# First inverse transform by parity halves, energy on GpSimd and absolute value on ScalarE in a state-space phase

## Chip, cores and metric

One core of one Trainium2 chip runs the whole program in one launch. The metric is the device time of the launch in microseconds (us). A turn, below, is what is done for one sequence in the steady part of the state-space phase.

## The reference, cut to what matters

The program is a stack of six blocks on 8 sequences of 256 tokens with 128 features, with feed-forward graphs, attention, two mixtures of experts and one state-space block. Only the last kind matters here. For each sequence (256 inner channels, 256 positions, 16 states):

```python
xz = einsum('bld,ed->bel', hidden_states, in_proj_w)
out   = mamba_branch(xz, ...)                    # selective scan, forward
out_b = mamba_branch(xz[:, :, ::-1], ...)        # and backward
x, z = split(xz, 2, axis=1)
xf = fftn(x, axes=(-2, -1))                      # over channels and positions
xc = conv_general_dilated(concat([xf.real, xf.imag]), fft_conv_w, (1,), [(2, 2)])
re, im = split(silu(xc + fft_conv_b), 2, axis=1)
x_out = ifftn(complex(re, im), axes=(-2, -1))
z_out = max(silu(z), axis=-1, keepdims=True)
v = abs(x_out * z_out)                           # complex magnitude
out_f = (v - mean(v)) / sqrt(var(v) + 1e-05)
y = out + out_b[:, :, ::-1] + out_f              # then the output projection
```

The Fourier transforms are products with cosine and sine matrices of size 256x256. The inverse over the channels is the part that is changed.

## The kernel before, in words

`mamba_phase` gives each engine one program, written out by hand; the engines meet by counting semaphores. `mamba_schedule` steps through the sequences with a pipeline of three: `f` is the sequence whose front part (projections, short convolution, delta) is computed, `m` the one in the middle (selective scan and frequency branch), `o` the one before, which is finished and added to the output. A step has eight slots, one for each unit of the scan: two directions with four groups of four states. Within an engine all work goes strictly in the order written.

- **VectorE**, `scan`: for each unit two products from the PSUM bank b (L1815), two scans of 1024 columns (L1822), two products with the PSUM bank c (L1827). After the units: `add_output` (L1887) in slot 6, `measure` in slot 7, the steps L1788 and L1793 at the end of slot 7, then, first in the next step, `energy` (L1832, re squared plus im squared), and in slot 0 `strengths` (the largest silu(z) L1837 and its magnitude zo L1840).
- **GpSimd**, `halve`: after a unit's L1827 it adds the four states to one, two instructions of 128x512 (L1942) and two of 128x256 (L1945). `parts` (L1959 to L1965) prepares the bf16 parts of B and C for the next sequence; it stands before `halve` in slots 4 and 6 (`BC_SLOTS`). `fetch` (L1951) copies the next input.
- **TensorE**: `spread` (L1538) fills banks b and c for a unit, `total` (L1550) adds a halved unit into y; the one for unit 6 of a sequence stands first in slot 0 of the next step, that for unit 7 in slot 1. `direct` (L1559) adds D times x, `project` makes the front products (L1443, L1450, L1464, L1471), `project_out` the output (L1575). `frequency` holds the frequency branch: the transform over positions (L1483), over channels (L1492), the convolution with five taps in nine pieces (L1503), the inverse over channels (L1513, slot 6), and over positions (L1522, slot 7). A float32 matmul of the program is two matmuls in the trace.
- **ScalarE**: `decay` (L1689, eight exponentials a unit, one unit ahead), copies of frequency results (L1698 before L1492, L1702 before L1503, silu L1708, L1714 into uk after the decay of unit 7, squares L1719), the front activations, and for `o` the square root L1730 first in a step, the scale by zo L1746, and the normalisation.

In slot 6 the inverse over channels is 2 halves of 4 matmuls, each with 512 moving columns (cosine and sine part of 256 positions):

```python
for c in range(XC_CH):
    last = nc.tensor.matmul(f_bank[(1 + kc) % 2][:, :], fs[:, c, kc * P:(kc + 1) * P], gi[:, c, :], ...)
```

The order on GpSimd and on ScalarE at the places that the change touches:

```python
for un in range(UNITS):                            # GpSimd
    if f and un in BC_SLOTS:
        parts(f, BC_SLOTS.index(un))
    if m:
        halve(m, un)
...
if o:                                              # ScalarE, first in a step
    act.wait_ge(s["sq2_sb"], o.b + 1)
    nc.scalar.activation(vv[:, :, :], vv[:, :, :], ACT.Sqrt).then_inc(s["v_sb"], 1)
```

## Time and profile before

| | |
|---|---|
| median of 3 runs | 2168.23 us (2166.3 to 2169.26) |
| the profiled execution: time, span | 2169.9 us, 2168.1 us |
| TensorE busy | 2026.5 us (93%) |
| VectorE busy | 1685.3 us (78%) |
| ScalarE busy | 1376.2 us (63%) |
| GpSimd busy | 1111.9 us (51%) |
| mean granted clock of TensorE | 0.964 |
| state-space phase, from the first to the last L1492 | 1422.8 to 2013.3 us |

Busy shares are means over phases with different limits; the state-space phase is the stretch from about 1380 to 2100 us, and what bounds it has to be read there. L12 is line 12 of the kernel. Names in the rows: PE is TensorE, PEld its weight loads, DVE VectorE, ACT ScalarE, POOL GpSimd. A row of a timeline with "x4" is four instructions that followed each other; consecutive instructions overlap a little, so distances between starts are used for what a block takes. In brackets stands the idle time before a row and whose result ended it.

### The profile page before, as it was taken

The numbers are of one execution on the slowest core, as the hardware profiler recorded it, in microseconds if no ns is written. First come the engines' busy times: TensorE is split into PE (matmuls) and PEld (weight loads), VectorE is DVE, ScalarE is ACT, GpSimd is POOL, SyncE is SP. The second block draws the span as 40 slices with busy tenths as digits, with TensorE's granted clock in tenths as the row PEclk, the third lists the DMA queues.
The fourth block names the chain that finished last, engine by engine and source line by source line (L and its number), as shares of the span: only waits on it lengthen the run. The fifth ranks groups of instructions, "written<-read, shape, count | busy, mean of one in ns | idle before, by whom it ended". The sixth has DMA issues, their size and how long they took to land. (4 is left out here: it accounts for less than half of the span.)

```text
span 2168.1 us, 40611 instructions
## 1 busy us (share of the span) xinstructions
PE 2026.5 (93%) x14620; PEld 1511.3 (70%) x14620; DVE 1685.3 (78%) x2918; ACT 1376.2 (63%) x2687; POOL 1111.9 (51%) x1509
## 2 busy tenths in 40 slices
PE   6999999986999996999999978799999999999879
PEld 5677777754888773777777745577877877877746
DVE  5777777766888875777777766489999999999984
ACT  1677777763777773677777653467586685685633
POOL 3655555613776764555555502345736647556423
PEclk8999999997999996999999998899999999999989
DMA  4656556630000003555565515000000000000000
GB/s 133 150 149 146 147 146 150 151 99 1 2 2 2 2 2 87 148 145 149 145 150 150 144 30 200 0 1 1 1 1 1 1 1 0 1 0 1 1 15 20
DMA packets 147750, 144.94 MB, mean 67 GB/s; under 512 B 14048, under 2 KB 106976, under 8 KB 146912
## 3 DMA queue, kind: packets, MB, share of 16 engines
q1 hardware_dynamic: 127968, 132.91, 22.6%
q10 hardware_dynamic: 19584, 9.44, 2.3%
q8 instruction: 118, 1.93, 0.4%
q14 instruction: 80, 0.66, 0.1%
HBM read 94.07 MB, written 38.80 MB: 61 GB/s over the span
## 5 line engine op out<-in xcount | busy, mean ns | idle before, releaser
L606 DVE TENSOR_REDUCE sb_f_mx<-ps_f_s 128x2 f32<-128x512 f32 x768 | 506.3, 686 | 215.7 <-PE ps_f_s L354 214.6
L530 ACT ACTIVATE sb_f_pt<-ps_f_t 128x1024 f32<-128x1024 f32 x384 | 382.0, 1023 | 113.6 <-issue 56.2
L1942 POOL TENSOR_TENSOR sb_mb_h<-sb_mb_h 128x512 f32<-128x512 f32 x128 | 164.6, 1307 | 305.9 <-DVE sb_mb_h L1827 304.8
L1822 DVE TENSOR_TENSOR_SCAN sb_mb_h<-sb_mb_da,sb_mb_h 128x1024 f32<-128x1024 f32 x128 | 304.4, 2417 | 5.4 <-ACT sb_mb_da L1689 5.4
L354 PE MATMUL ps_f_s<-sb_f_stack 96*128 96x256 bf16 x1536 | 287.7, 280 | 20.2 <-DMA sb_f_stack<-f_scr 12.6
L1503 PE MATMUL ps_mb_f<-sb_mb_fc,sb_mb_cw 128*128 128x256 f32 x1280 | 285.1, 379 | 4.3 <-ACT sb_mb_fc L1702 4.3
L1503 PEld LDWEIGHTS ps_mb_f<-sb_mb_fc,sb_mb_cw 128*128 128x128 f32 x1280 | 238.9, 190 | 38.0 <-ACT sb_mb_fc L1702 6.3
L371 PE MATMUL ps_f_t<-sb_f_stack 128*128 128x256 bf16 x1536 | 233.2, 274 | 4.5 <-ACT sb_f_pt L530 3.3
L1689 ACT ACTIVATE sb_mb_da<-sb_mb_dl,sb_mb_an 128x255 f32<-128x255 f32 x512 | 210.8, 495 | 31.2 <-DVE sb_mb_h L1822 30.7
L354 PEld LDWEIGHTS ps_f_s<-sb_f_stack 96*128 96x128 bf16 x1536 | 140.9, 99 | 108.3 <-issue 43.0
L427 PE MATMUL ps_f_a<-sb_f_pt,sb_f_v 128*32 128x256 f32 x3072 | 187.7, 385 | 1.6 <-ACT sb_f_v L579 1.6
L371 PEld LDWEIGHTS ps_f_t<-sb_f_stack 128*128 128x128 bf16 x1536 | 143.6, 97 | 34.9 <-ACT sb_f_pt L530 5.6
L1815 DVE TENSOR_TENSOR sb_mb_h<-ps_mb_b,sb_mb_dx 128x1024 f32<-128x1024 f32 x128 | 149.9, 1211 | 4.5 <-PE ps_mb_b L1538 4.5
L1827 DVE TENSOR_TENSOR sb_mb_h<-sb_mb_h,ps_mb_c 128x1024 f32<-128x1024 f32 x128 | 148.6, 1200 | 1.5 <-PE ps_mb_c L1538 1.5
L1016 POOL TENSOR_SCALAR sb_at_pr<-sb_at_pr,sb_at_rinv 128x256 f32<-128x256 f32 x128 | 115.9, 922 | 60.1 <-DVE sb_at_rinv L939 60.1
L711 POOL CAST sb_f_parts<-sb_f_qf 128x512 bf16<-128x512 f32 x96 | 60.5, 630 | 162.0 <-ACT sb_f_qf L557 162.0
L427 PEld LDWEIGHTS ps_f_a<-sb_f_pt,sb_f_v 128*32 128x32 f32 x3072 | 91.6, 111 | 73.3 <-issue 25.4
L694 POOL TENSOR_SCALAR sb_f_nmx<-sb_f_mx 128x16 f32<-128x16 f32 x96 | 36.4, 379 | 196.7 <-DVE sb_f_mx L606 196.5
L1056 ACT ACTIVATE sb_at_pr<-ps_at_sc,sb_at_nmx 128x256 f32<-128x256 f32 x256 | 118.1, 482 | 5.4 <-DVE sb_at_nmx L933 3.5
L1945 POOL TENSOR_TENSOR sb_mb_h<-sb_mb_h 128x256 f32<-128x256 f32 x128 | 118.2, 946 | 0.0
L715 POOL TENSOR_TENSOR sb_f_r<-sb_f_qf,sb_f_parts 128x512 f32<-128x512 f32 x96 | 113.7, 1185 | 7.7
L720 POOL TENSOR_TENSOR sb_f_parts<-sb_f_r,sb_f_parts 128x512 bf16<-128x512 f32 x96 | 111.8, 1165 | 7.7
(250 smaller groups left out, 4145.0 us busy)
## 6 DMA issues: line engine op xcount, KB each, us to landing
f_scr<-sb_f_parts SPq DMA_DIRECT2D x96, 384.0 KB, 2.7
sb_f_stack<-f_scr SPq DMA_DIRECT2D x192, 192.0 KB, 3.1
sb_f_stack<-f_scr SPq DMA_DIRECT2D x192, 128.0 KB, 3.1
sb_f_stack<-f_scr SPq DMA_DIRECT2D x192, 64.0 KB, 3.3
sb_f_stack<-sb_f_mrow ACTq DMA_DIRECT2D x96, 96.0 KB
sb_mb_cw<-in_cw SPq DMA_DIRECT2D x1, 5120.0 KB, 20.0
sb_prep_wn<-in_wn SPq DMA_DIRECT2D x6, 512.0 KB, 7.5
sb_m_w<-in_w SPq DMA_DIRECT2D x6, 256.0 KB, 3.2
```

The source lines that it names most:

```text
L354: last = nc.tensor.matmul(s_bank[j % 2][:, h, :], stack[0:ROWS, a.n % STACKS, 0, g * GROUP + pair * 2 + h, half * P:(half + 1) * P], stack ...
L371: last = nc.tensor.matmul(t_bank[i % 2][:, h, :], stack[:, e.n % STACKS, 1, g * GROUP + h, half * P:(half + 1) * P], stack[:, e.n % STACKS ...
L427: last = nc.tensor.matmul(act_bank[h * SLOT:(h + 1) * SLOT, g * N:(g + 1) * N], v[:, u.two, half, g * GROUP + h, :], pt[:, u.two, g, half, ...
L530: nc.scalar.activation(pt[:, e.two, g, half, :, :], t_bank[i % 2][:, :, :], ACT.Exp).then_inc(s["pt_sb"], 1)
L606: nc.vector.tensor_reduce(mx[:, a.two, half, head:head + 2], s_bank[j % 2][:, :, :], AX.X, ALU.max)\
L1503: last = nc.tensor.matmul(f_bank[(1 + oc // 2) % 2][:, (oc % 2) * N:(oc % 2 + 1) * N], cw[:, ic, tap, oc * P:(oc + 1) * P], fc[:, ic, tap: ...
L1689: last = nc.scalar.activation(da[:, un % 2, c, i, 1:N], dl[:, m.parity, r, c, 1:N], ACT.Exp, scale=an[:, r, c, n:n + 1])
L1815: nc.vector.tensor_tensor(hb[:, c, :, :], b_bank[:, :, :], dx[:, m.parity, r, c:c + 1, :].broadcast_to([P, SG, N]), ALU.mult)\
L1822: nc.vector.tensor_tensor_scan(flat, da[:, un % 2, c, :, :].rearrange("p i n -> p (i n)"), flat, 0.0, ALU.mult, ALU.add).then_inc(s["scan_ ...
L1827: nc.vector.tensor_tensor(hb[:, c, :, :], hb[:, c, :, :], c_bank[:, :, :], ALU.mult).then_inc(s["hc_sb"], 1)
L1942: nc.gpsimd.tensor_tensor(hb[:, c, 0:2, :], hb[:, c, 0:2, :], hb[:, c, 2:4, :], ALU.add).then_inc(s["half_sb"], 1)
L1945: nc.gpsimd.tensor_tensor(hb[:, c, 0, :], hb[:, c, 0, :], hb[:, c, 1, :], ALU.add).then_inc(s["hs_sb"], 1)
```

## The change

The inverse over channels uses that its matrix, split into even and odd frequencies, gives both halves of the positions from one product each: the even and the odd part are computed for half of the columns (TensorE, now all in slot 6, first half), copied to the buffer `fc`, and GpSimd makes the sum and the difference (`meet`) into `uk`. The stationary operand takes every second row (`kc::2`). The host orders the frequencies by parity. `meet` stands on GpSimd ahead of `parts` and `halve` of slot 6. `direct` for the second direction moves from slot 7 to slot 6. `energy` goes from VectorE to GpSimd, first in the step, and zo from VectorE to an Abs on ScalarE in slot 0.

```diff
 TensorE, frequency
-                elif slot == 6:
-                    kc = half
-                    if kc == 0:
-                        pe.wait_ge(s["f_sb"], seen + 4)
-                    for c in range(XC_CH):
-                        last = nc.tensor.matmul(f_bank[(1 + kc) % 2][:, :], fs[:, c, kc * P:(kc + 1) * P], gi[:, c, :],
-                                                start=c == 0, stop=c == XC_CH - 1)
-                    if kc == 1:
-                        last.then_inc(s["f_ps"], 1)
+                elif slot == 6 and half == 0:
+                    pe.wait_ge(s["f_sb"], seen + 4)
+                    for kc in range(2):
+                        for odd in range(2):
+                            for ri in range(2):
+                                c = 2 * ri + odd
+                                last = nc.tensor.matmul(f_bank[kc][:, odd * N:(odd + 1) * N], fs[:, c, kc::2],
+                                                        gi[:, c, :].rearrange("p (t a n) -> p t a n", t=2, a=2)[:, :, 0, :],
+                                                        start=ri == 0, stop=ri == 1)
+                    last.then_inc(s["f_ps"], 1)
                 elif slot == 7 and half == 1:
-                    pe.wait_ge(s["f_sb"], seen + 5)
+                    pe.wait_ge(s["uk_sb"], m.b + 1)
...
                     if m and slot == 6:
                         total(m, slot - 2)
                         direct(m, 0)
+                        direct(m, 1)
                         spread(m, slot, 1)
...
-                    if m and slot == 7:
-                        direct(m, 1)
 ScalarE
                 elif slot == 1:
+                    since(act, "uk_sb", m.b)
...
                     for kc in range(2):
-                        last = nc.scalar.activation(uk[:, kc, :], f_bank[(1 + kc) % 2][:, :], ACT.Copy)
+                        last = nc.scalar.activation(fc[:, 2 * kc:2 * kc + 2, PAD:PAD + N],
+                                                    f_bank[kc][:, :].rearrange("p (c n) -> p c n", c=2), ACT.Copy)
...
                     if o and slot == 0:
+                        act.wait_ge(s["zmax"], o.b + 1)
+                        nc.scalar.activation(zo[:, :], zm[:, :], ACT.Abs).then_inc(s["zo_sb"], 1)
                         act.wait_ge(s["zo_sb"], o.b + 1)
 VectorE
-            def energy(o):
-
-                dve.wait_ge(s["f_sb"], FREQ * (o.b + 1))
-                nc.vector.scalar_tensor_tensor(vv[:, :, :], sq[:, :, 0:N], 1.0, sq[:, :, N:2 * N], ALU.mult, ALU.add).then_inc(s["sq2_sb"], 1)
-
             def strengths(o):
...
+                since(dve, "zo_sb", n - 1)
                 nc.vector.tensor_reduce(zm[:, :], sz[:, o.parity, :, :], AX.X, ALU.max).then_inc(s["zmax"], 1)
-                dve.wait_ge(s["zmax"], n)
-                since(dve, "vz_sb", n - 1)
-                nc.vector.scalar_tensor_tensor(zo[:, :], zm[:, :], -1.0, zm[:, :], ALU.mult, ALU.max).then_inc(s["zo_sb"], 1)
...
-                if o:
-                    energy(o)
 GpSimd
+            def meet(m):
+
+                pool.wait_ge(s["f_sb"], m.b * FREQ + 5)
+                v = uk[:, :, :].rearrange("p k (t a n) -> p k t a n", t=2, a=2)
+                eo = fc[:, :, PAD:PAD + N].rearrange("p (k e) (t n) -> p k e t n", k=2, t=2)
+                nc.gpsimd.tensor_tensor(v[:, :, :, 0, :], eo[:, :, 0, :, :], eo[:, :, 1, :, :], ALU.add)
+                nc.gpsimd.tensor_tensor(v[:, :, :, 1, :], eo[:, :, 0, :, :], eo[:, :, 1, :, :], ALU.subtract).then_inc(s["uk_sb"], 1)
+
+            def energy(o):
+
+                pool.wait_ge(s["f_sb"], FREQ * (o.b + 1))
+                since(pool, "yt_sb", o.b)
+                nc.gpsimd.tensor_tensor(vv[:, :, :], sq[:, :, 0:N], sq[:, :, N:2 * N], ALU.add).then_inc(s["sq2_sb"], 1)
...
             def step(f, m, o):
+                if o:
+                    energy(o)
                 for un in range(UNITS):
+                    if m and un == UNITS - 2:
+                        meet(m)
                     if f and un in BC_SLOTS:
                         parts(f, BC_SLOTS.index(un))
 layout (host)
+    parity = np.concatenate([np.arange(r * 2 * P + a, (r + 1) * 2 * P, 2) for r in range(2) for a in range(2)])
...
-        "gi": rows(inverse).astype(f),
+        "gi": rows(inverse[parity]).astype(f),
```

The convolution's output channels `cw` and its bias `cb` are ordered by `parity` in the same way.

## Rows read from the trace of the kernel before

**Rows 1.** Table by stretches, one turn; columns: stretch, length, busy (instructions), PEclk, DMA

```profile
1674.21:1758.98 84.77, 83.66 (x384) 65.02 (x385) 83.01 (x67) 58.44 (x112) 49.66 (x41) 1.00 0.00 1
```

**Rows 2.** List of waits, same turn: microseconds in total, times, longest

```profile
PE ps_mb_f L1503 <- ACT sb_mb_fc L1702: 0.4, 1, 0.4
```

**Rows 3.** Timeline of TensorE: start, length (us), engine, line, operation

```profile
1647.74 7.03 PE L1513 MATMUL ps_mb_f<-sb_mb_gi,sb_mb_yk 128*128 128x512 f32 x16
...
1658.97 7.03 PE L1522 MATMUL ps_mb_f<-sb_mb_gi,sb_mb_uk 128*128 128x512 f32 x16
1665.84 0.60 PE L1538 MATMUL ps_mb_b<-sb_mb_bc,sb_mb_sel 128*128 128x256 bf16 x4
1666.27 1.03 PE L1550 MATMUL ps_mb_y<-sb_mb_h,sb_ident 128*128 128x256 f32 x4
...
1667.58 1.88 PE L1483 MATMUL ps_mb_f<-sb_mb_fa,sb_mb_ny 128*128 128x512 f32 x4
1669.30 3.62 PE L1443 MATMUL ps_mb_w<-sb_mb_xb,sb_mb_wc 128*128 128x256 f32 x16
...
1674.21 3.72 PE L1492 MATMUL ps_mb_f<-sb_mb_yk,sb_mb_gm 128*128 128x256 f32 x16 [0.49 <-ACT sb_mb_yk L1698]
```

**Rows 4.** Timeline of ScalarE, same stretch

```profile
1649.38 3.29 ACT L1689 ACTIVATE sb_mb_da<-sb_mb_dl,sb_mb_an 128x255 f32<-128x255 f32 x8
1654.81 1.08 ACT L1714 ACTIVATE sb_mb_uk<-ps_mb_f 128x512 f32<-128x512 f32 x2 [2.13 <-PE ps_mb_f L1513]
...
1673.04 0.63 ACT L1730 ACTIVATE sb_mb_vv<-sb_mb_vv 128x512 f32<-128x512 f32 x1
```

**Rows 5.** Timeline of VectorE, same stretch

```profile
1646.91 5.39 DVE L1822 TENSOR_TENSOR_SCAN sb_mb_h<-sb_mb_da,sb_mb_h 128x1024 f32<-128x1024 f32 x2
...
1656.14 0.42 DVE L1887 TENSOR_TENSOR sb_x<-sb_x,ps_mb_w 128x256 f32<-128x256 f32 x1 [1.59 <-PE ps_mb_w L1575]
...
1658.74 4.47 DVE L1822 TENSOR_TENSOR_SCAN sb_mb_h<-sb_mb_da,sb_mb_h 128x1024 f32<-128x1024 f32 x2
...
1665.98 2.00 DVE L1788 SCALAR_TENSOR_TENSOR sb_mb_dl<-sb_mb_dl,sb_mb_e 128x1024 f32<-128x1024 f32 x1
...
1669.57 1.22 DVE L1832 SCALAR_TENSOR_TENSOR sb_mb_vv<-sb_mb_uk 128x512 f32<-128x512 f32 x1
1670.71 2.34 DVE L1815 TENSOR_TENSOR sb_mb_h<-ps_mb_b,sb_mb_dx 128x1024 f32<-128x1024 f32 x2
...
1680.31 0.84 DVE L1840 SCALAR_TENSOR_TENSOR sb_mb_zo<-sb_mb_zm 128x2 f32<-128x2 f32 x1
```

**Rows 6.** Timeline of GpSimd, same stretch

```profile
1647.51 2.65 POOL L1959 TENSOR_TENSOR sb_mb_bcr<-sb_mb_bcf,sb_mb_bc 128x256 f32<-128x256 f32 x1
...
1653.03 0.66 POOL L1965 TENSOR_TENSOR sb_mb_bc<-sb_mb_bcr,sb_mb_bct 32x256 bf16<-32x256 f32 x1
...
1664.40 2.50 POOL L1942 TENSOR_TENSOR sb_mb_h<-sb_mb_h 128x512 f32<-128x512 f32 x2 [6.75 <-DVE sb_mb_h L1827]
1666.86 3.38 POOL L1945 TENSOR_TENSOR sb_mb_h<-sb_mb_h 128x256 f32<-128x256 f32 x2
```

**Rows 7.** Single lines: shortest/median/longest in ns, first and last start

```profile
L1945 POOL TENSOR_TENSOR sb_mb_h<-sb_mb_h x128: 715/732/2722, 1422.8 to 2089.4; 128x256 f32<-128x256 f32 x128
...
L1959 POOL TENSOR_TENSOR sb_mb_bcr<-sb_mb_bcf,sb_mb_bc x16: 667/2652/2667, 1393.8 to 1986.6; 128x256 f32<-128x256 f32 x16
...
L1961 POOL CAST sb_mb_bct<-sb_mb_bcr x16: 391/2272/2276, 1394.5 to 1989.3; 32x256 bf16<-32x256 f32 x16
...
L1513 PEld LDWEIGHTS ps_mb_f<-sb_mb_gi,sb_mb_yk x128: 189/190/193, 1479.4 to 2074.6; 128*128 128x128 f32 x128
```

**Rows 8.** Table by stretches and timeline of TensorE around its gap at 2008.5

```profile
2012.00:2018.00 6.00, 5.33 (x18) 4.19 (x19) 6.00 (x5) 5.80 (x12) 0.30 (x1) 0.72 0.01 3
...
2012.18 0.61 PE L1538 MATMUL ps_mb_b<-sb_mb_bc,sb_mb_sel 128*128 128x256 bf16 x4 [3.65 <-DVE sb_mb_h L1815]
2013.29 5.41 PE L1492 MATMUL ps_mb_f<-sb_mb_yk,sb_mb_gm 128*128 128x256 f32 x16 [0.49 <-ACT sb_mb_yk L1698]
```

More of the change, by code:

```diff
@@ L1409, in mamba_phase @@
                  "b_ps", "c_ps", "da_sb", "dbu_sb", "scan_sb", "hc_sb", "half_sb", "hs_sb", "y_ps", "ym_sb", "dd_sb", "dd_ps",
-                 "f_ps", "f_sb", "sq2_sb", "v_sb", "vz_sb", "st_sb", "mv_sb", "sd_sb", "rs_sb", "nm_sb", "vn_sb", "yt_sb", "o_ps", "x_sb"]
+                 "f_ps", "f_sb", "uk_sb", "sq2_sb", "v_sb", "vz_sb", "st_sb", "mv_sb", "sd_sb", "rs_sb", "nm_sb", "vn_sb", "yt_sb", "o_ps", "x_sb"]
         s = {n: k.sem(f"mb_{n}", ctx) for n in names}
@@ L2071, in layout @@
         "gm": rows(np.concatenate([cos2, -sin2, sin2], 1)).reshape(P, DC, 3, CH_I).astype(f),
-        "gi": rows(inverse).astype(f),
-        "cw": m["fft_conv_w"].transpose(1, 2, 0).reshape(XC_CH, P, FREQ_TAPS, 2 * CH_I).transpose(1, 0, 2, 3),
-        "cb": a["L1_attn_fft_conv_b"].reshape(XC_CH, P).T,
+        "gi": rows(inverse[parity]).astype(f),
+        "cw": m["fft_conv_w"][parity].transpose(1, 2, 0).reshape(XC_CH, P, FREQ_TAPS, 2 * CH_I).transpose(1, 0, 2, 3),
+        "cb": a["L1_attn_fft_conv_b"][parity].reshape(XC_CH, P).T,
         "gate_w": a["L1_ffn_gate_w"],
```

## The prediction

> **What bounds the kernel now.** I read the table by stretches first, with one stretch for one turn of the state-space phase: from the start of one sequence's channel transform (L1492) to the next one's. Seven such turns follow each other; the five in the middle last 84.77 us each, and the reader is to see TensorE and VectorE both busy for 83 of them at a granted clock of 1.00, ScalarE for 58 and GpSimd for 50 [rows 1]. So neither bound engine leaves room for a stall, and relief of one alone gains little. The list of waits then says how TensorE loses its last microsecond: 0.4 us before L1503 for ScalarE's copy L1702 [rows 2], and the timeline shows 0.5 us before L1492 for L1698 [rows 3]. Last I read the timelines of the four engines around the second half of a turn (the inverse transforms, units 6 and 7, and the hand-over to the next sequence), because every edit but one acts there [rows 3 to 6].
>
> Two things in them carry the argument. **The order on GpSimd:** after halving unit 5 it goes through `parts` at once, from 1647.51, and is through with halving unit 6 long before TensorE wants it at 1666.27. **GpSimd and VectorE exclude each other** when VectorE reads two SBUF tensors (scan, steps, energy, zo). A 128x256 subtract on GpSimd has a minimum of 0.667 us and a median of 2.652; L1945 a median of 0.732 and a maximum of 2.722 [rows 7]. The scan pair that meets `parts` takes 5.39 us against 4.47 undisturbed [rows 5]. Each such instruction waits for the whole one of the other engine, and they alternate.
>
> **The change, part by part**, in the profile's clock of this turn.
>
> 1. First inverse transform. L1513 has 16 machine matmuls of 512 columns; 16 of that form take 1665.84-1658.97 = 6.87 us, 0.43 each [rows 3]. After the change there are 16 of 256 columns, half of it: 3.44 us (L1443, 16 of 256 columns, takes 3.62 with its last one's tail). TensorE has 3.43 us less to do. `direct` r=1 moves ahead of it: 4 matmuls of 256 columns as in total(7), which takes 1667.58-1666.27 less a spread of 0.43 (1666.27-1665.84), 0.87 us. So L1513 starts at 1647.74+0.87 = 1648.61 and ends at 1652.05; the same 0.87 drops out of slot 7. The stationary operand is now read with a step of two. No row has that. A load lasts 0.19 us and hides beside a matmul's 0.215 [rows 7]; it can stay so (0), or take twice as long, and then the block takes 16x0.38 = 6.1 us and the copies come 2.2 us later. I take 0, by the row of these same loads, and keep 2.2 for the range. The Trainium skill (SBUF — State Buffer, section "Door 1: The DMA port swizzle") says that fp32 can be strided up to four elements with no penalty; by that the sum stands as I take it, by the other end it is 2.2 us a turn more, and no row here shows it.
>
> 2. The copies. ScalarE is in its decay block until 1649.38+3.29 = 1652.67, and only then copies (1.08 us for two) [rows 4]. The copies end at 1653.8 instead of 1655.9: of the 3.43 us saved, less 0.87, 2.1 arrive.
>
> 3. `meet` on GpSimd, two adds of 512 elements. L1942 has that form: 2.50 for two [rows 6]; at worst each waits for a scan, +2.2. They begin as VectorE starts PSUM-fed work, so I take 2.5: uk is complete at 1656.35. Between L1513 and L1522 TensorE has now 1658.97-1647.74-6.87 = 4.36 us of other work (spread, out-projection, total(5), `direct`, L1450, spread), without `direct` 3.49; so it is done at 1655.5 and waits 0.9 for uk. L1522 then runs 1656.45 to 1663.3, the next spread to 1663.75.
>
> 4. What queues behind `meet`. GpSimd is in order, and `meet` stands before `parts` and before halving unit 6. It now idles from 1647.5 to 1653.85, where it did `parts`. `parts` begins at 1656.35 just as VectorE's scans of unit 7 do (VectorE no longer idles 1.59 us before L1887 but starts it at 1653.6), the same meeting as before, so it takes the same 6.19 us (1647.51 to 1653.70 [rows 6]), to 1662.55. Halving unit 6 then falls on the steps L1788 and L1793, as halving unit 7 did: that took 1664.40 to 1666.86+3.38, 5.84 us [rows 6]. It ends at 1668.5. TensorE's total(6) stands first in the next slot and needs it at 1663.75: **a wait of 4.8 us**, and everything on TensorE is queued behind it.
>
> 5. Energy. Halving unit 7 starts at 1668.5 and meets the scans of unit 0, which want to start at about 1670.2 (the steps end at 1667.9, the L1815 pair takes 2.3): two L1942 to 1671.0, scan 2.2 (half of 4.47), L1945 0.65, scan 2.2, L1945 0.65, to 1676.7. Energy is queued behind it: 1.27, to 1678.0. On VectorE it was done at 1670.8 [rows 5]. ScalarE's square root L1730 waits for it, with L1698, the silu L1639 and the decay of unit 1 queued behind. L1730 at 1678.05 and then 1.17 us as before [rows 4] give L1492 a start at 1679.25. TensorE, from 1668.6, has total 0.87, spread 0.43, L1483 1.72, L1443 3.46 and spread 0.43 = 6.9 us, to 1675.5, and **waits 3.75 us**. Before, L1492 started at 1674.21.
>
> 6. VectorE loses energy (start to start 1.14 us [rows 5]) and zo (0.76 net). It is not what ends a turn after the change, so I count them at nothing; its delay of unit 0's scan by GpSimd is inside step 5. Were the waits of steps 4 and 5 not there, TensorE would set the turn at 81.3 us and VectorE, at 84.77 less its idle 1.6 and these 1.9, would lie at the same length. The Trainium skill (Perfetto Trace Analysis, "Optimizing Scalar/DVE Operations") warns that work moved between these two engines might not help, as they share a read port; by it, too, these 1.9 us give nothing.
>
> 7. Abs on ScalarE, two elements a partition: between nothing and half of L1714's pair, 0.54 [rows 4], before L1702 and so L1503; against it goes ScalarE's wait for VectorE's zo, which ended at 1681.15 [rows 5]. Taken as zero. The host's reordering costs no device time.
>
> 8. Clock. After a gap of 3.65 us on TensorE the granted clock averaged 0.72 over 6 us, and the block L1492 took 5.41 us instead of 3.72 [rows 3, 8]: 1.7 lost. After the wait of step 4 such a stretch only eats into the wait of step 5; after that of step 5 it costs at most 1.7-0.4, since L1503 waits for ScalarE. I take 0.6 a turn between 0 and 1.3.
>
> **Sum.** A middle turn goes from 84.77 to 84.77+1679.25-1674.21 = 89.8: +5.0. Six of them +30.2; the first, with no out-projection and no earlier sequence, +5.9; after the last L1492 VectorE is 2 us ahead but energy comes later, +0.6; clock 7x0.6 = 4.2. Together +41 us. The profiled execution took 2169.9 us (span 2168.1), 1.7 over the median of the runs, so 2211 for it and **2209 for the median**.
>
> **Rivals.**
> - *GpSimd keeps up (faster).* Place: halving unit 6. With every instruction at its minimum [rows 7], `parts` takes 0.67+0.39+0.39+0.66 and the gaps, 2.3 us, and a halving 2.50+2x0.72, 3.9, done at 1662.7, before TensorE's 1663.75; energy by 1667. The turn is then TensorE's, 81.3 us: seven times -3.5 is -24.6, **2144**. It decides at 7.4 us from `meet` to the end of the halving; I get 12.1. For it: GpSimd is idle for 35 of 84.77 us [rows 1]. Against: the rows above, where each of these instructions doubles beside a scan.
> - *Slower still.* The second `meet` add loses to the scan of unit 7, or the stepped loads double: +2.2 a turn, **2226**. The first decides if the adds start 1 us later or take over 2.2 each.
> - *Less slow.* L1945 gets ahead of unit 0's scan, which it misses by 0.8 us: -2.2 a turn, **2194**.
> - *It cancels*, 2168: only if the first rival holds at half its size.
>
> **How the numbers follow.** Forecast 0.60; keeps up 0.12; slower still 0.13; less slow 0.12; cancels 0.03. Within 0.2% (4.3 us) is what a measurement cannot tell from no change. Faster 0.12, same 0.03, slower 0.85. The range takes in the less slow and the still slower case with the clock at its ends: 2186 to 2230, leaving out the two that need GpSimd to keep up.
>
> **What would show it.** Right: turns of about 90 us; TensorE waiting on GpSimd L1945-to-be at total(6) for 4 to 5 us and on ScalarE before the channel transform for 3 to 4 us, once a turn; ScalarE waiting for the energy; `parts` of the second branch 9 us later against L1513; VectorE idle several us a turn before its unit 1 scan, for the decay; the L1513 block at 3.4 us. Wrong: total(6) without a wait; turns under 85 us; the stepped loads as TensorE's bound; `meet` instructions at over 2 us.

## The result, and the profile after

| | before | after |
|---|---|---|
| median of 4 runs each, us | 2167.68 (2166.3 to 2169.26) | 2199.03 (2197.62 to 2200.71) |
| profiled execution, us (span) | 2169.9 (2168.1) | 2200.7 (2198.7) |
| mean granted clock of TensorE | 0.964 | 0.957 |
| first L1698, us into the span | 1418.11 | 1420.49 |
| seven turns, L1698 to L1698, us | 86.31, 84.39, five of 84.77 | 91.01, 88.85, 88.85, 89.03, three of 88.84 |
| their sum | 594.55 | 624.25 |
| last L1698 to the end | 155.42 | 153.97 |

The ratio is 1.014 (1.0128 to 1.0153): 31 us slower, where 41 were forecast; 2199.03 us stand against a forecast of 2209 in a range of 2186 to 2230. The 30.6 us between the spans are the turns' +29.7, +2.4 ahead of the first L1698 and -1.45 behind the last one.

Line numbers from about L1500 on have moved: the block over channels L1513 is now L1514, over positions L1522 is L1523, total L1550 is L1551, spread L1538 is L1539; halving L1942 and L1945 are L1937 and L1940, `parts` L1959 to L1965 are L1968 to L1974, energy L1832 is L1954, the square root L1730 is L1732, the copies L1714 are L1715. The two adds of `meet` are L1947 and L1948.

First the table by stretches, for 6.8 us in which the granted clock was low and for the whole turn that follows them (columns as in [rows 1]: stretch, length, busy of TensorE, its weight loads, VectorE, ScalarE, GpSimd, granted clock, DMA):

```profile
1677.80:1684.60 6.80, 4.97 (x12) 2.93 (x13) 6.76 (x5) 4.14 (x9) 6.80 (x5) 0.53 0.00 0
1689.82:1778.67 88.85, 82.72 (x384) 66.14 (x384) 82.50 (x65) 57.98 (x112) 57.22 (x45) 0.96 0.00 1
```

Beside [rows 1] the turn (second line) is 4.08 us longer, and TensorE and VectorE now both idle 6 us in it; neither is full any more. GpSimd's busy time rose from 49.66 to 57.22 us, ScalarE's is the same within 0.5 us. A turn that got longer while no engine is full is made of waits on each other. The list of waits over the phase names them (total us, times, longest):

```profile
POOL sb_mb_uk L1947 <- ACT sb_mb_fc L1715: 59.3, 8, 8.0
...
ACT sb_mb_vv L1732 <- POOL sb_mb_vv L1954: 51.3, 8, 6.9
...
PE ps_mb_y L1551 <- POOL sb_mb_h L1940: 35.7, 8, 4.7
...
PE ps_mb_f L1492 <- ACT sb_mb_yk L1698: 10.4, 7, 4.8
...
PE ps_mb_f L1523 <- POOL sb_mb_uk L1948: 4.9, 7, 1.5
```

GpSimd waits up to 8 us a time for the copies, ScalarE 6.9 for the energy, TensorE 4.7 for a halved state. Before, the wait for the halved state stood once in the phase, with 3.3 us, and L1492's seven waits came to 3.8 us; here 4.8 of its 10.4 are the last turn's, behind which no sequence follows. The timeline of TensorE in the turn that answers to [rows 3]:

```profile
1659.99 3.62 PE L1514 MATMUL ps_mb_f<-sb_mb_gi,sb_mb_yk 128*128 128x256 f32 x16
...
1667.68 7.13 PE L1523 MATMUL ps_mb_f<-sb_mb_gi,sb_mb_uk 128*128 128x512 f32 x16 [0.57 <-POOL sb_mb_uk L1948]
1674.65 0.60 PE L1539 MATMUL ps_mb_b<-sb_mb_bc,sb_mb_sel 128*128 128x256 bf16 x4
1679.63 2.07 PE L1551 MATMUL ps_mb_y<-sb_mb_h,sb_ident 128*128 128x256 f32 x4 [4.38 <-POOL sb_mb_h L1940]
1681.50 1.06 PE L1539 MATMUL ps_mb_c<-sb_mb_bc,sb_mb_sel 128*128 128x256 bf16 x4
1682.36 2.82 PE L1483 MATMUL ps_mb_f<-sb_mb_fa,sb_mb_ny 128*128 128x512 f32 x4
1685.02 3.62 PE L1443 MATMUL ps_mb_w<-sb_mb_xb,sb_mb_wc 128*128 128x256 f32 x16
...
1689.82 3.72 PE L1492 MATMUL ps_mb_f<-sb_mb_yk,sb_mb_gm 128*128 128x256 f32 x16 [0.75 <-ACT sb_mb_yk L1698]
```

and GpSimd in the same stretch:

```profile
1665.11 1.28 POOL L1947 TENSOR_TENSOR sb_mb_uk<-sb_mb_fc 128x512 f32<-128x512 f32 x1 [7.96 <-ACT sb_mb_fc L1715]
1666.35 1.28 POOL L1948 TENSOR_TENSOR sb_mb_uk<-sb_mb_fc 128x512 f32<-128x512 f32 x1
1667.59 0.67 POOL L1968 TENSOR_TENSOR sb_mb_bcr<-sb_mb_bcf,sb_mb_bc 128x256 f32<-128x256 f32 x1
...
1673.01 0.67 POOL L1974 TENSOR_TENSOR sb_mb_bc<-sb_mb_bcr,sb_mb_bct 32x256 bf16<-32x256 f32 x1
1673.75 2.49 POOL L1937 TENSOR_TENSOR sb_mb_h<-sb_mb_h 128x512 f32<-128x512 f32 x2
1676.21 3.37 POOL L1940 TENSOR_TENSOR sb_mb_h<-sb_mb_h 128x256 f32<-128x256 f32 x2
1679.54 2.50 POOL L1937 TENSOR_TENSOR sb_mb_h<-sb_mb_h 128x512 f32<-128x512 f32 x2
1682.00 5.39 POOL L1940 TENSOR_TENSOR sb_mb_h<-sb_mb_h 128x256 f32<-128x256 f32 x2
1687.35 1.27 POOL L1954 TENSOR_TENSOR sb_mb_vv<-sb_mb_uk 128x512 f32<-128x512 f32 x1
```

ScalarE there:

```profile
1663.99 1.05 ACT L1715 ACTIVATE sb_mb_fc<-ps_mb_f 128x512 f32<-128x512 f32 x2
...
1688.65 0.63 ACT L1732 ACTIVATE sb_mb_vv<-sb_mb_vv 128x512 f32<-128x512 f32 x1 [6.69 <-POOL sb_mb_vv L1954]
```

The reader is to see one order. GpSimd takes its first `meet` add at 1665.11, as the copies end at 1665.04; before, it did `parts` in that idle time [rows 6]. `parts` starts at 1667.59, in the same moment as unit 7's scan, and takes 6.1 us; halving of unit 6 follows at 1673.75 and ends at 1679.58; total(6), L1551, starts at 1679.63 after 4.38 us of nothing. Then halving 7, 7.8 us long beside unit 0's scan, then the energy, and 30 ns behind it ScalarE's square root, for which it had idled 6.69 us.

The changed block itself did what was meant: 16 matmuls in 3.62 us at L1514 instead of 7.03. The turn is longer by what stands in GpSimd's queue behind it.

### The profile page after: what moved, and what is told of

The parts are those of the page before. It is cut to its first block and busy times, and to the rows that moved or that the text cites. A ratio compares the mean times of both kernels' runs of the same rounds, so it can differ in the third digit from the quotient of the medians.

```text
span 2198.7 us, 40634 instructions
## 1 busy us (share of the span) xinstructions
PE 2008.2 (91%) x14620; PEld 1514.4 (69%) x14620; DVE 1680.7 (76%) x2902; ACT 1374.7 (63%) x2695; POOL 1169.9 (53%) x1533
## 5 line engine op out<-in xcount | busy, mean ns | idle before, releaser
L1826 DVE TENSOR_TENSOR_SCAN sb_mb_h<-sb_mb_da,sb_mb_h 128x1024 f32<-128x1024 f32 x128 | 315.6, 2505 | 35.8 <-ACT sb_mb_da L1689 35.8
L354 PE MATMUL ps_f_s<-sb_f_stack 96*128 96x256 bf16 x1536 | 286.4, 279 | 22.0 <-DMA sb_f_stack<-f_scr 13.9
L1937 POOL TENSOR_TENSOR sb_mb_h<-sb_mb_h 128x512 f32<-128x512 f32 x128 | 166.5, 1322 | 216.4 <-DVE sb_mb_h L1831 215.3
L1940 POOL TENSOR_TENSOR sb_mb_h<-sb_mb_h 128x256 f32<-128x256 f32 x128 | 144.9, 1153 | 0.0
## 6 DMA issues: line engine op xcount, KB each, us to landing
sb_mb_cw<-in_cw SPq DMA_DIRECT2D x1, 5120.0 KB, 19.6
```

What stands on the lines that cost most here:

```text
L354: last = nc.tensor.matmul(s_bank[j % 2][:, h, :], stack[0:ROWS, a.n % STACKS, 0, g * GROUP + pair * 2 + h, half * P:(half + 1) * P], stack ...
L1826: nc.vector.tensor_tensor_scan(flat, da[:, un % 2, c, :, :].rearrange("p i n -> p (i n)"), flat, 0.0, ALU.mult, ALU.add).then_inc(s["scan_ ...
L1937: nc.gpsimd.tensor_tensor(hb[:, c, 0:2, :], hb[:, c, 0:2, :], hb[:, c, 2:4, :], ALU.add).then_inc(s["half_sb"], 1)
L1940: nc.gpsimd.tensor_tensor(hb[:, c, 0, :], hb[:, c, 0, :], hb[:, c, 1, :], ALU.add).then_inc(s["hs_sb"], 1)
```

## The experiments

Ten kernels ran, each timed in several rounds beside the kernel before. Medians of before in the three groups that were timed together: 2168.43 (runs 1 to 4), 2170.0 (5 to 8), 2169.15 (9 and 10). Ratios are to these.

**1. Order alone.** The changed kernel with two statements of GpSimd exchanged.

```diff
                 for un in range(UNITS):
-                    if m and un == UNITS - 2:
-                        meet(m)
                     if f and un in BC_SLOTS:
                         parts(f, BC_SLOTS.index(un))
+                    if m and un == UNITS - 2:
+                        meet(m)
```

> The changed kernel with one swap on GpSimd: in slot 6 parts stands ahead of meet, halving of unit 6 behind both. Theory 1 (the order on GpSimd: the wait inside meet holds up parts and two halvings): meet starts at the same place against L1514, halving unit 6 is done about 3.5 us sooner, the wait of total(6) falls from 4.4 to about 1 us, a turn to 83.5 to 84.5 us (88.85 in the changed kernel, 84.77 before), the time to 2160 to 2168. Theory 2 (the longer way ScalarE, GpSimd, TensorE to uk is what costs): uk is as late as in the changed kernel, so about 2199. Theory 3 (GpSimd's added load, with the exclusion against VectorE, wherever it stands): the same instructions run, so 2195 to 2199.

2160.29 us, ratio 0.9962 (0.995 to 0.9974): 39 us faster than the changed kernel, 8 faster than before, and what theory 1 gave. Six of its turns last 82.8 us, the first 87.4. GpSimd:

```profile
1725.91 2.67 POOL L1968 TENSOR_TENSOR sb_mb_bcr<-sb_mb_bcf,sb_mb_bc 128x256 f32<-128x256 f32 x1
...
1731.45 0.66 POOL L1974 TENSOR_TENSOR sb_mb_bc<-sb_mb_bcr,sb_mb_bct 32x256 bf16<-32x256 f32 x1
1733.03 1.28 POOL L1947 TENSOR_TENSOR sb_mb_uk<-sb_mb_fc 128x512 f32<-128x512 f32 x1 [0.91 <-ACT sb_mb_fc L1715]
...
1735.50 6.54 POOL L1937 TENSOR_TENSOR sb_mb_h<-sb_mb_h 128x512 f32<-128x512 f32 x2
1742.01 1.41 POOL L1940 TENSOR_TENSOR sb_mb_h<-sb_mb_h 128x256 f32<-128x256 f32 x2
...
1749.19 1.26 POOL L1954 TENSOR_TENSOR sb_mb_vv<-sb_mb_uk 128x512 f32<-128x512 f32 x1
```

and TensorE:

```profile
1735.60 7.13 PE L1523 MATMUL ps_mb_f<-sb_mb_gi,sb_mb_uk 128*128 128x512 f32 x16 [0.61 <-POOL sb_mb_uk L1948]
...
1743.47 1.13 PE L1551 MATMUL ps_mb_y<-sb_mb_h,sb_ident 128*128 128x256 f32 x4 [0.30 <-POOL sb_mb_h L1940]
...
1751.65 1.56 PE L1492 MATMUL ps_mb_f<-sb_mb_yk,sb_mb_gm 128*128 128x256 f32 x6 [0.65 <-ACT sb_mb_yk L1698]
```

`parts` is back in the idle time, though each of its first two instructions still meets a scan (2.67 us, 2.27); `meet` starts as soon as the copies are there; the halving of unit 6, 6.54 and 1.41 us, is twice held by a scan and even so costs TensorE only 0.30. uk comes at the same distance from L1514 as in the changed kernel (wait 0.61 against 0.57). So the longer way from L1514 to uk, which was the rival theory, costs 0.6 us a turn and not four.

What bounds this kernel is VectorE. One turn of it, and one of run 3 below, which moves the energy but has no `meet` (columns as in [rows 1]):

```profile
1668.82:1751.65 82.83, 80.80 (x385) 64.93 (x385) 82.66 (x65) 58.26 (x113) 57.41 (x44) 1.00 0.00 1
```

```profile
1670.57:1755.20 84.63, 83.48 (x385) 65.01 (x385) 81.10 (x66) 58.26 (x113) 50.88 (x42) 1.00 0.00 1
```

VectorE idles 0.17 us of the 82.83 and TensorE 2.0. For the same instructions VectorE is busy 82.66 us here and 81.10 in run 3, where GpSimd is busy 6.5 us less. I put the difference down to `meet` and what it sets off: the added load has a price after all, 1.6 us of VectorE's time a turn, which shows once the order is mended.

**2. Energy back on VectorE**, everything else as changed (`meet` keeps a wait for it, since it writes uk, which energy reads).

```diff
 VectorE
+                if o:
+                    energy(o)
 GpSimd
                 pool.wait_ge(s["f_sb"], m.b * FREQ + 5)
+                since(pool, "sq2_sb", m.b)
...
-                if o:
-                    energy(o)
```

> The changed kernel with energy back on VectorE ahead of its unit 0; meet and Abs stay. Theory 1: total(6) waits 4.4 us as in the changed kernel; only the 0.75 us before L1492 and some 0.3 us before L1503 go, a turn is about 87.8 us, the time about 2192; VectorE's idle 4.6 us before the scan of unit 1 goes and gains nothing. Rival (the late energy, with ScalarE behind it, is the main cost): a turn near 85 us, 2170 to 2175. Theory 3 (load): one of three added instructions gone, about 2189.

2183.56 us, 1.007 (1.0058 to 1.0081). All three numbers were missed: taking the energy back is worth 15.4 us of the 31, about twice what I had written. TensorE still waits for the halving (34.7 us in 8 waits, against 35.7), so that part is as described; L1492 waits no more, but for 0.25 us once. The profiled execution is the slowest of the six, 2188.56 us. Its turns are uneven, from 86.5 to 88.1, and the clock sorts them. The third turn and the fourth (columns as in [rows 1]):

```profile
1596.12:1682.83 86.71, 81.75 (x385) 66.00 (x384) 81.72 (x66) 58.26 (x113) 55.11 (x43) 0.98 0.00 1
1682.83:1770.54 87.71, 82.78 (x385) 66.42 (x384) 84.07 (x67) 58.25 (x113) 57.44 (x45) 0.96 0.00 1
```

Behind the gap at total(6), 4.4 us long in both, the granted clock was low for 3.4 us in the third and for 6.8 in the fourth. The four turns with 6.8 us of it last 87.6 to 88.1, as theory 1 had it (87.8); the three with 3.4 last 86.5 to 86.7. In the changed kernel this difference does not show, since L1492 waits there anyway.

**3. The small parts alone**, with the old transform: energy on GpSimd, Abs on ScalarE.

```diff
 ScalarE
                     act.wait_ge(s["f_ps"], seen + 5)
+                    since(act, "sq2_sb", m.b)
...
+                        nc.scalar.activation(zo[:, :], zm[:, :], ACT.Abs).then_inc(s["zo_sb"], 1)
 VectorE
-                if o:
-                    energy(o)
 GpSimd
+                if o:
+                    energy(o)
```

> The kernel before with only energy on GpSimd and the absolute value on ScalarE; the inverse transform as before, no meet. Theory 1: halving unit 7 ends at its old place and energy behind it is done before ScalarE's table load for the square root, so nothing waits; VectorE has 1.9 us a turn less and TensorE sets the turn: 84.6 to 84.8 us, 2165 to 2169, same as before. Theory 3 (load and exclusion): 1 to 2 us a turn, 2175 to 2182. A theory in which VectorE bounds the kernel before: 82.9 us a turn, 2154.

2166.28 us, 0.9993 (0.9984 to 1.0001), turns of 84.63: no difference, as expected. Moving the energy and the Abs, together, neither costs nor gives anything that could be told as long as GpSimd's queue is not held up.

**4. `meet` on VectorE**, ahead of add_output in slot 6.

```diff
 VectorE
                         scan(m, slot)
+                    if m and slot == UNITS - 2:
+                        meet(m)
                     if o:
 GpSimd
-                    if m and un == UNITS - 2:
-                        meet(m)
```

> The changed kernel with the sum and the difference on VectorE, in slot 6 after the scan of unit 6 and ahead of L1884, where VectorE idles 1.3 us; energy stays on GpSimd. Theory 1: GpSimd runs parts and the halvings as before the change, total(6) does not wait, TensorE has its 3.4 us; VectorE comes near it as bound: a turn of 82.5 to 83.5 us, 2151 to 2160, faster than before. Theory 2 (the way to uk): uk is only about 1.5 us sooner than in the changed kernel, a turn near 87 us, 2188.

2173.83 us, 1.0027 (1.0017 to 1.0037). A miss: I had expected 2151 to 2160. The timeline of TensorE says which queue I had overlooked:

```profile
1739.41 1.76 PE L1450 MATMUL ps_mb_w<-sb_mb_xb,sb_mb_win 128*128 128x256 f32 x4 [2.11 <-DVE sb_x L1893]
```

L1450 writes into the PSUM bank w, out of which add_output (L1893 there) reads the output projection. The bank is free when add_output is done, and add_output now stands behind `meet` on VectorE. It is the same mistake on another engine.

**5. Runs 1 and 2 together**: `parts` ahead of `meet`, and energy on VectorE; the edits are those two.

> The kernel of e1 (parts ahead of meet) with energy back on VectorE. In e1 the energy was done 0.05 us before ScalarE's table load for the square root, so on GpSimd it costs nothing there. Theory 1: taking it back gains nothing and gives VectorE 1.1 us more ahead of unit 0, for which TensorE's spread of unit 1 waits already: a turn of 83.3 to 84 us (82.8 in e1), 2162 to 2168. Rival (energy on GpSimd costs wherever meet stands, as e2 gained 15 us): 2145 to 2150.

2166.2 us, 0.9985 (0.9976 to 0.9995), as theory 1 gave, turns mostly 83.8 to 84.4. With `parts` first, GpSimd is the better place for the energy, by 1 us a turn (run 1 has 82.8), which fits the full VectorE of run 1; with `parts` last it was the worse one, by 15 us over the kernel. The same edit has two signs, by what stands ahead of it in the queue.

**6. `meet` on VectorE behind add_output**, the rest as in run 4.

```diff
 VectorE
                             add_output(o)
-                        elif slot == OUT_SLOT + 1:
+                    if m and slot == UNITS - 2:
+                        meet(m)
+                    if o:
+                        if slot == OUT_SLOT + 1:
                             measure(o)
```

> The kernel of e4 (meet on VectorE) with meet behind add_output instead of ahead of it. In e4 TensorE stood 2.1 us before L1450 for add_output (L1893), which was queued behind meet, and then ran L1523 at a lower clock (7.68 us for 16). Theory 1: this wait and the low clock go, total(6) does not wait, a turn of 82 to 83.4 us, 2152 to 2162. Rival (VectorE is too full for the two adds, wherever they stand): a turn of 85 us as in e4, 2172.

2170.72 us, 1.0009 (0.9999 to 1.0019), turns of 84.1 to 85.0: a miss again. L1450's wait is gone, but TensorE has small waits all along now (L1840 is here the second add of `meet`):

```profile
1737.02 7.13 PE L1523 MATMUL ps_mb_f<-sb_mb_gi,sb_mb_uk 128*128 128x512 f32 x16 [1.02 <-DVE sb_mb_uk L1840]
...
1746.00 0.60 PE L1539 MATMUL ps_mb_c<-sb_mb_bc,sb_mb_sel 128*128 128x256 bf16 x4 [0.54 <-DVE sb_mb_h L1831]
...
1752.50 0.61 PE L1539 MATMUL ps_mb_b<-sb_mb_bc,sb_mb_sel 128*128 128x256 bf16 x4 [0.72 <-DVE sb_mb_h L1819]
1754.20 5.41 PE L1492 MATMUL ps_mb_f<-sb_mb_yk,sb_mb_gm 128*128 128x256 f32 x16 [1.09 <-ACT sb_mb_yk L1698]
```

Three of them wait for VectorE, and the fourth for ScalarE, whose decay waited for VectorE's steps (11.6 us in 7 waits); L1492 then ran partly at half clock. GpSimd's halving meets the two adds of `meet` in both runs: from the first add's start to the next instruction's it is 2.68 us here and 2.30 in run 4. VectorE, the second full engine of [rows 1], is then what bounds a turn: in the second to fourth turn, of 84.1 to 84.4 us, it idles 0.2 to 0.6 us, TensorE 3.4 to 3.7.

**7. The wait alone.** The kernel before, with no work added, moved or removed: GpSimd only waits at the place of `meet` for the same copies.

```diff
                 for un in range(UNITS):
+                    if m and un == UNITS - 2:
+                        pool.wait_ge(s["f_sb"], m.b * FREQ + 5)
                     if f and un in BC_SLOTS:
```

> The kernel before with one line more: GpSimd waits in slot 6, ahead of parts, for ScalarE's copies L1714, as meet makes it wait; no work is added or moved. Theory 1 (the wait's place in the order is what costs): parts begins at the copies' end, halving unit 6 falls on the scans of unit 7, total(6) waits about 0.6 us and VectorE is 2 us later with the steps, so that spread of unit 1 and L1492 come 1 to 3 us later: a turn of 85.5 to 87.5 us, 2174 to 2188. Theory 3 (load): nothing added, 2168.

2184.02 us, 1.0066 (1.0054 to 1.0078): **one wait, and no instruction more, costs 14 us**, 13.0 of them in the turns, within what theory 1 gave (2174 to 2188). GpSimd:

```profile
1745.80 0.67 POOL L1959 TENSOR_TENSOR sb_mb_bcr<-sb_mb_bcf,sb_mb_bc 128x256 f32<-128x256 f32 x1 [8.44 <-ACT sb_mb_uk L1714]
...
1748.20 4.48 POOL L1942 TENSOR_TENSOR sb_mb_h<-sb_mb_h 128x512 f32<-128x512 f32 x2
```

VectorE:

```profile
1748.57 6.26 DVE L1822 TENSOR_TENSOR_SCAN sb_mb_h<-sb_mb_da,sb_mb_h 128x1024 f32<-128x1024 f32 x2
```

TensorE:

```profile
1764.73 0.61 PE L1538 MATMUL ps_mb_b<-sb_mb_bc,sb_mb_sel 128*128 128x256 bf16 x4 [1.75 <-DVE sb_mb_h L1815]
```

The wait ends at 1745.80. `parts` is short, 2.3 us, but then the halving runs against unit 7's scans: its first pair takes 4.48 us instead of 2.50, the scans 6.26 instead of 4.47 [rows 5]. The delay reaches TensorE at a spread, which waits 1.75 us for VectorE's products; four of the turns last 86.57 us, 1.8 more than before. So the load of `meet` and energy is not needed to make the kernel slower, since this kernel has neither. It adds to it: the wait alone costs 14 us, and the swap of run 1, with that load in the queue, is worth 39.

**8. Run 1 with the last sequence's energy on VectorE**, where no turn follows that could hide it.

```diff
 VectorE
+                if o and o.b == B - 1:
+                    energy(o)
 GpSimd
-                if o:
+                if o and o.b < B - 1:
                     energy(o)
```

> The kernel of e1 with the energy of the last sequence alone on VectorE. Seven turns stay as in e1 (82.8 us). In e1 the stretch from the last L1698 to the end took 158.6 us against 155.4 before, with TensorE waiting 6.3 us for the last join and the clock low after it. Theory 1: the late energy behind the halving of unit 7 makes that, and the tail falls by 2 to 4 us: 2156 to 2159. Rival (the tail is longer for another reason): 2160.

2159.91 us, 0.9955 (0.9942 to 0.9967). In the profile the stretch behind the last L1698 is 2.3 us shorter than in run 1 (156.23 against 158.57), but the two times cannot be told apart.

**9. A longer `meet`**: one more add of 512 elements ahead of its two, in the changed kernel. It writes to vv, which is overwritten later. (`meet` is L1948 to L1951 in this kernel, `parts` L1972 to L1978.)

```diff
+                since(pool, "yt_sb", m.b)
+                nc.gpsimd.tensor_tensor(vv[:, :, :].rearrange("p k (t n) -> p k t n", t=2),
+                                        eo[:, :, 0, :, :], eo[:, :, 1, :, :], ALU.add).then_inc(s["more_sb"], 1)
                 nc.gpsimd.tensor_tensor(v[:, :, :, 0, :], eo[:, :, 0, :, :], eo[:, :, 1, :, :], ALU.add)
...
                 pool.wait_ge(s["f_sb"], FREQ * (o.b + 1))
+                pool.wait_ge(s["more_sb"], o.b + 1)
```

> The changed kernel with one more add of 512 elements in meet, its result into a buffer that is free then: 1.25 us more on GpSimd between the copies and uk. Theory 1 (from the copies on, a turn is one chain through meet, parts, two halvings, energy and the square root, without slack): a turn grows by at least 1.25 us, and by up to 3.5 if the last add loses to the scan of unit 7, which wants to start within 0.1 us of it: 2208 to 2223. Rival (GpSimd has slack, as it idles 40% of the turn; the waits come from elsewhere): less than 3 us in all, 2199 to 2202.

2197.44 us (2191 to 2201), 1.0117 (1.0093 to 1.014): no slower than the changed kernel, against my theory's 2208 and more. GpSimd:

```profile
1752.08 3.33 POOL L1951 TENSOR_TENSOR sb_mb_uk<-sb_mb_fc 128x512 f32<-128x512 f32 x1
1755.38 2.65 POOL L1972 TENSOR_TENSOR sb_mb_bcr<-sb_mb_bcf,sb_mb_bc 128x256 f32<-128x256 f32 x1
...
1768.01 3.40 POOL L1940 TENSOR_TENSOR sb_mb_h<-sb_mb_h 128x256 f32<-128x256 f32 x2
```

TensorE:

```profile
1755.47 7.13 PE L1523 MATMUL ps_mb_f<-sb_mb_gi,sb_mb_uk 128*128 128x512 f32 x16 [3.87 <-POOL sb_mb_uk L1951]
...
1765.64 1.13 PE L1551 MATMUL ps_mb_y<-sb_mb_h,sb_ident 128*128 128x256 f32 x4 [2.60 <-POOL sb_mb_h L1940]
...
1775.82 3.72 PE L1492 MATMUL ps_mb_f<-sb_mb_yk,sb_mb_gm 128*128 128x256 f32 x16 [3.00 <-ACT sb_mb_yk L1698]
```

The third add now meets unit 7's scan and takes 3.33 us, and TensorE waits 3.87 us for uk. But that pushed `parts` and the halvings to other places among the scans: `parts` takes 4.3 us instead of 6.1, halving 7's second part 3.40 instead of 5.39, and total(6) waits 2.60 instead of 4.38. The turn shown is one of the long ones, 90.4 us, with 9.5 us in these three waits against 5.7 in the changed kernel; in four of the seven turns total(6) does not wait at all. Behind the first turn, of 91.8, they run from 86.8 to 90.4, and the seven sum to 623.6 us against 624.3, in a profiled execution (2201.49 us) that is the slowest of the four. So the length of this chain is not a sum of durations that shifts with its start; it depends on which instruction meets which scan.

**10. Halving first.** The changed kernel, with `parts` of slot 6 behind the halving.

```diff
                     if f and un in BC_SLOTS:
-                        parts(f, BC_SLOTS.index(un))
+                        if un != UNITS - 2:
+                            parts(f, BC_SLOTS.index(un))
                     if m:
                         halve(m, un)
+                    if f and un == UNITS - 2:
+                        parts(f, 1)
```

> The changed kernel with parts of slot 6 behind the halving of unit 6 instead of ahead of it; meet stays first. Theory 1: the delay moves to another reader. total(6) no longer waits over 1.5 us, but the B and C parts are ready 3 to 5 us after TensorE's spread for the next sequence's unit 0 (after L1523) wants them: a turn of 86.5 to 88.5 us, 2182 to 2197. Rival (only total(6) and the energy are urgent, parts have time): a turn of 83 to 84 us, 2160 to 2168.

2189.43 us, 1.0086 (1.007 to 1.0103), as theory 1 gave. TensorE:

```profile
1759.06 1.04 PE L1539 MATMUL ps_mb_b<-sb_mb_bc,sb_mb_sel 128*128 128x256 bf16 x4 [4.79 <-POOL sb_mb_bc L1974]
```

The wait has left total(6) and stands now, with 4.79 us, at the spread, which needs what `parts` writes (32.9 us in 7 waits). Of the two that stand behind the wait, it is the later one that TensorE waits for.

Taken together: runs 1, 7 and 10 show the place of the wait in GpSimd's queue as the cause; run 1 rules out the longer way to uk, and runs 1 and 3, which carry the load or part of it and are no slower than before, rule out GpSimd's load by itself. What stands behind the wait makes it dearer: 14 us with the old work, 39 with `meet` and energy.

## Why the prediction was right and wrong

**Direction and the main mechanism**, the queue behind `meet` and the wait at total(6), were right; the second wait, before L1492, was mostly not there, and the clock term not at all. Distances from the start of L1514, forecast and measured: copies done 5.2 and 5.05 us; uk complete 7.7 and 7.6; L1523 starts 7.8 and 7.7; halving 6 begins 13.9 and 13.8, ends 19.9 and 19.6; energy done 29.4 and 28.6; L1492 starts 30.6 and 29.8. Step 4's wait at total(6) was forecast 4.8, measured 4.38. The range held the time.

**By its steps.**

**Step 1** held. 16 matmuls of 256 columns take 3.62 us, as L1443's do, with the stepped stationary operand. Its loads:

```profile
L1514 PEld LDWEIGHTS ps_mb_f<-sb_mb_gi,sb_mb_yk x128: 195/196/197, 1482.1 to 2100.2; 128*128 128x128 f32 x128
```

They are 6 ns longer than in [rows 7], and hidden. The Trainium skill (SBUF — State Buffer, section "Door 1: The DMA port swizzle") has fp32 strided this far for free, and in the time the trace agrees; the bound of 2.2 us was not needed.

**Steps 2 and 3** held: the adds took 1.28 us each and slipped in ahead of the scan, the second ending (1667.63) as the scan was issued (1667.59). The margin was no larger than the 1 us that the prediction gave it: in run 9, 1.25 us later, the last add lost to the scan. Step 3's wait was 0.57, not 0.9.

**Step 4** held, with the wait 0.4 shorter. `parts` stood 7.8 us later against the block than before; the sign named 9 us, the prediction's own times give 8.0.

**Step 5 was mis-sized in two ways.** The chain to L1492 was 0.8 us shorter than worked out, from several pieces of 0.1 to 0.4 (copies, `parts`, both halvings), so a middle turn grew by 4.08 and not 5.04: over seven turns 29.7 and not 36.1. That is the larger part of the miss. And of the wait of 3.75 us that it put before L1492, 0.75 stood there: 0.8 went with the shorter chain, and 2.2 because TensorE did the work ahead of it partly at half clock. In the other turns L1492 waited 0.6 to 1.3 us, and 4.77 in the last. VectorE idled 4.60 us before its scan of unit 1, waiting for the decay, as forecast.

**Step 8 failed.** It had seen that low clock after the first gap would only eat into the second wait, and then added 0.6 us a turn for a second stretch behind it, 4.2 in all. Behind six of the seven second waits no such stretch came (0.75 us in the turn shown, with L1492 at full clock after it); only in the last turn, where L1492 waited 4.77 us, did a second stretch of 6.8 us follow, and L1492 took 5.73 us. The middle turns also show that the first stretch is free. In the turn of the rows above total(6), spread and L1483 took 2.4 us more than before, and L1492 waited 0.75 us. In a later turn the granted clock was low for 3.4 instead of 6.8 us:

```profile
1857.51 1.31 PE L1551 MATMUL ps_mb_y<-sb_mb_h,sb_ident 128*128 128x256 f32 x4 [4.38 <-POOL sb_mb_h L1940]
...
1859.46 3.02 PE L1483 MATMUL ps_mb_f<-sb_mb_fa,sb_mb_ny 128*128 128x512 f32 x4
...
1867.69 3.72 PE L1492 MATMUL ps_mb_f<-sb_mb_yk,sb_mb_gm 128*128 128x256 f32 x16 [1.32 <-ACT sb_mb_yk L1698]
```

Here L1492 waits 1.32 us, and from L1551's start to L1492's it is 10.18 us against 10.19. The turns are equal. What the clock took, the wait gave back. Run 2, where L1492 does not wait, shows the other side: there the same two lengths of low clock make turns of 86.5 to 86.7 and of 87.6 to 88.1 us.

**Step 6** held for this kernel and not beyond it. With the order mended, taking the energy off VectorE gives 1 us a turn (run 5 against run 1). Its estimate of VectorE without waits, 81.3 us, is what VectorE is busy in run 3 (81.10) and not in run 1 (82.66): it left out that more work on GpSimd makes VectorE's scans and steps longer. The Trainium skill's warning (Perfetto Trace Analysis, "Optimizing Scalar/DVE Operations"), that moving work between VectorE and GpSimd might not help, is borne out by run 3 (no difference); in this pair the move helps.

**Step 7** held (run 3).

**Ahead and behind.** The tail was forecast at +0.6 and measured at -1.45; ahead of the first turn +2.4 was not forecast. Of the latter, 1.1 stands already ahead of the first channel block of the phase (L1443 at 1383.58 against 1382.48), in stages that the change does not touch; the other 1.3 goes with 6.8 us of low clock instead of 3.4 around the first L1698, and was not tried. It need not be the change's: in the profiled executions of the ten runs, with the same stages ahead, the first L1698 stands anywhere from 1414.4 to 1420.0. The tail was not taken apart either.

The miss in one line: turns 6.4 us less than forecast, the clock term 4.2 less, the tail 2.1 less, the stretch ahead 2.4 more. That is 10.3 less than 41, the 31 measured.

**What the experiments corrected beyond it.** I had given the late energy half of what run 2 showed. Part of it is the clock: behind the first turn, those of run 2 with 6.8 us of low clock are 0.8 to 1.3 us shorter than in the changed kernel, about as written, those with 3.4 are 2.1 to 2.4 shorter. The first turn, 3.0 shorter, is another part. For the rest my reading is that both waits lie in one ring (GpSimd, ScalarE, TensorE, VectorE and back), so that the two can't be priced one by one; no run shows that by itself. Run 9 shows the limit of the whole method of step 5: adding durations along the chain came out within 1 us, as it kept every meeting with a scan; a shift of 1.25 us changed the meetings, and the sum with them.

**The rivals.** That GpSimd keeps up was wrong for this kernel and right for run 1, whose turn, 82.8 us, is near the 81.3 that this rival gave for TensorE plus the waits that are left (0.61, 0.30, 0.18 and 0.65, together 1.7). The engine that is full there is not TensorE, as this rival had it, but VectorE. The point from which it decides was put rightly: 7.4 us from the end of `meet` to the end of the halving. The changed kernel took 12.0 (12.1 forecast), run 1 took 7.9 and waited 0.30. What the prediction did not say is that a swap of two statements takes `parts` out of that stretch. Slower still did not come: `meet` met no scan and the stepped loads cost nothing. (Its 2226 is 2.2 us a turn on top of the 2211 of the profiled execution; on the 2209 of the median it is 2224.) Its condition came true in run 9, where the last add started with the scan and lost to it, and even so the time did not rise. Less slow, at 2194, was nearer than the forecast, but not by its mechanism: halving 7 still lost to unit 0's scan, with 5.39 us for its second part.

Open is how much of run 1's 8 us against before is the phase's: in its profiled execution 2.9 us had been won ahead of the first L1698, the turns gave 10.35, and the tail lost 3.15. Run 8, the same kernel but for the last energy, gains only 0.8 us ahead of the first L1698, with turns within 0.1 us of run 1's, so most of the 2.9 belongs to that one execution. In the first turn of run 1, 87.4 us, L1523 waited 3.54 us for uk, where the later ones wait 0.6: the second add of `meet` met a scan there and took 3.30 us instead of 1.28.

## What to carry to other kernels

Before adding an instruction that waits to an engine with much idle time, list what stands behind it in that engine's queue, and put it behind everything that is ready earlier; the wait alone cost here 14 us, beside 31 for the whole change. A price worked out along a chain holds only as long as every instruction meets the same one on the other engine: try the swap and the shift as well as the sum. When the order is mended, look again for the full engine: here it was VectorE, which the moved work had been meant to relieve. Where a gap and a low clock come ahead of a wait that is there anyway, count one of them.

## What the hardware showed that was not expected

- GpSimd and VectorE take turns for whole instructions, and the price of one GpSimd instruction is set by the moment: the cast of 32x256 takes 0.39 us alone and 2.27 behind a scan, the pair L1937 2.50 us or 6.54 when both meet scans (run 1). The Trainium skill (SBUF — State Buffer, "Who interferes with whom") says that issue order decides who is blocked. The trace agrees where the order can be seen: in the changed kernel the second `meet` add starts 1.24 us ahead of the scan and takes 1.28 us. Where both start in the same moment of the trace the outcome goes either way: in run 9 the add at 1752.08 takes 3.33 us beside a scan of 1752.08, and in the changed kernel the subtract at 1667.59 takes 0.67 beside a scan of 1667.59.
- After a gap of 4.4 us on TensorE the granted clock was 0.5 (1.2 GHz) for 6.8 us in four of the seven turns and for 3.4 us in the other three. Behind the gaps of 0.57 to 1.32 us in the turns shown it stayed high. In run 6 gaps of 0.72 and 1.09 us, with one spread between them, stand at the same place in five turns; behind three of them it fell for 3.4 us, behind two it stayed at 1.00.
- 128x512 fp32 adds cost GpSimd 1.26 to 1.29 us in the rows above wherever no scan is in the way. On VectorE the first add of `meet` took 0.69 us in run 4 and 1.63 in run 6, the second 1.76 and 1.21, with GpSimd's halving beside them in both.
